# Attention's order of work computed by a list schedule, with the values product in quarters of a chunk

### What does this kernel compute?

```python
xn = _layernorm(x, axis=-1)
# attention
Q = (xn @ WQ + bQ) ...; K = ...; V = ...              # b, h, s, dh
scores = einsum('bhqd,bhkd->bhqk', Q, K) / sqrt(16)
scores = where(causal, scores, -100000.0)
A = softmax(scores, axis=-1)
Z = einsum('bhqk,bhkd->bhqd', A, V)
attn = einsum('bhsd,de->bse', Z, WO) + 16 * bO
# feed-forward with per-batch low-rank terms in W1 and W2
h = gelu(xn @ (W1 + scale * m1).T + b1);  ffn = h @ (W2 + scale * m2).T + b2
out = x + attn + ffn
```

### What was edited?

The rule per step is replaced by a class that walks through time with a duration for each job on each engine, and lays one job at a time: a score or maxima job where its reader would otherwise run dry, else a small job, else values, else what can start first. The values job is cut into four pieces of 128 queries in place of two of 256. The buffers, the sums and the other jobs stay as they were; loops over `ORDER` now go over a flat list, and the input loads and the loads of y hang on the first score job of a step or on a `pv` job.

```diff
 
 NA = sum(pieces[0][1] < CUT for pieces in MAXIMA)
 LEAD = 12
-STEP_COST = 96
-V_LAG = 2
-PRS = V_LAG + 1
-Z_LAG = 3
+PASSES = 4
+PIECES = 4
+PRS = 3
 TURN_LAG = 4
 LOAD_EVERY = 3
 SUM_STEP = 5
@@ -121,62 +120,186 @@
             + [("negate", n + 1, 0)] + lead[:TURN_LAG] + [("turn", n + 1, 0)] + lead[TURN_LAG:])
 
...
-def step_order(n, s):
-    jobs = maxima_jobs(n)[s]
-    half = (len(jobs) + 1) // 2
-    vn, vs = divmod(NS * n + s - V_LAG, NS)
-    values = [("V", vn, vs, piece) for piece in range(2)] if vn >= 0 else [None, None]
-    order = [("S", n, s, 0)] + jobs[:half] + [("S", n, s, 1), values[0], ("S", n, s, 2)] + jobs[half:] + [("S", n, s, 3), values[1]]
-    return [job for job in order if job] + list(step_end(n, s))
...
+class Forecast:
+    COLUMN = 1 / 2400
+    LATE = 0.23
+    SIGNAL = 0.055
+    SCORES_AHEAD = 0.1
+    MAXIMA_AHEAD = 0.3
+    MAXIMA_PULL = 0.02
+    MAXIMA_EARLY = 16
+    def __init__(self):
+        self.order = []
+        self.pe = self.act = self.dve = self.pool = 0.0
+        self.bank = [0.0] * 3
+        self.ring = [0.0] * RING
...
+    @staticmethod
+    def columns(s, piece):
+        c, j = STEPS[s]
+        return PASSES * max(0, CH // PIECES * (piece + 1) - max(CH - width(c, j), CH // PIECES * piece))
+    @staticmethod
+    def reading(unit):
+        return sum(piece[3] / 960 + 0.08 for piece in MAXIMA[unit])
+    def candidates(self):
+        found = {}
+        step = NS * self.scores[self.si][0] + self.scores[self.si][1] if self.si < len(self.scores) else NS * QUADS
+        if self.si < len(self.scores) and self.vi // PIECES > step - PRS:
+            w = width(*STEPS[step % NS])
+            landed = self.landed.get((step // NS, int(step % NS >= FIRST[CB - 1])))
+            if landed is not None:
+                found["S"] = max(self.pe, self.bank[-3] + self.SIGNAL, landed), self.act - (self.pe + w * self.COLUMN + self.LATE)
+        if self.vi < len(self.values):
+            n, s, piece = self.values[self.vi]
+            if NS * n + s < step:
+                start = max(self.pe, self.probs[n, s] + self.SIGNAL)
+                if s in FIRST and piece == 0:
+                    start = max(start, self.kept.get(NS * n + s, 0.0) + self.SIGNAL)
+                found["V"] = start, 0.0
+        if self.mi < len(self.maxima) and self.si > self.due[self.mi] - self.MAXIMA_EARLY:
+            job = self.maxima[self.mi]
+            if job[0] == "M":
+                found["M"] = max(self.pe, self.ring[-RING] + self.SIGNAL), self.dve - (self.pe + 0.43 + self.LATE)
+            elif job[0] == "negate":
+                found["N"] = self.pe, 0.0
+            else:
+                found["N"] = max(self.pe, self.negated[job[1:]], self.bank[-3]) + self.SIGNAL, 0.0
+        if self.rest:
+            job, ready = self.rest[0]
+            found["R"] = max(self.pe, ready + self.SIGNAL, self.bank[-3] + self.SIGNAL if job[0] != "heads" else 0.0), 0.0
+        return found
+    def choose(self):
+        found = self.candidates()
+        free = {name: lag for name, (start, lag) in found.items() if start <= self.pe + 0.03}
+        if "N" in free:
+            return "N", self.pe
+        ahead = {"S": self.SCORES_AHEAD}
+        if "M" in free:
+            ahead["M"] = self.MAXIMA_AHEAD + self.MAXIMA_PULL * (self.si - self.due[self.mi])
+        dry = [(free[name] - ahead[name], name) for name in ahead if name in free and free[name] < ahead[name]]
+        if "R" in free and not dry:
+            return "R", self.pe
+        if dry:
+            return min(dry)[1], self.pe
+        for name in ("V", "S", "M"):
+            if name in free:
+                return name, self.pe
+        start, name = min((start, name) for name, (start, _) in found.items())
+        return name, max(start, self.pe)
+    def lay(self):
+        name, start = self.choose()
+        if name == "S":
+            n, s, h = self.scores[self.si]
+            self.si += 1
+            self.order.append(("S", n, s, h))
+            w = width(*STEPS[s])
+            self.pe = start + w * self.COLUMN
+            begin = max(self.act, self.pe + self.LATE)
+            self.act = begin + 0.05 + w * 0.00085
+            done = begin + 0.175 + w * 0.00083
+            self.bank.append(done)
+            if STEPS[s][1] >= TT * STEPS[s][0] and h % 2 == 1:
+                self.pool = max(self.pool, done + 0.1) + 0.37
+                done = self.pool + 0.05
+            self.probs[n, s] = done
+            if n >= QB and s == SUM_STEP and h == 0:
+                self.rest.append((("sum", n - QB), 0.0))
+        elif name == "V":
+            n, s, piece = self.values[self.vi]
+            self.vi += 1
+            self.order.append(("V", n, s, piece))
+            self.pe = start + self.columns(s, piece) * self.COLUMN
+            if piece == PIECES - 1 and s + 1 in FIRST:
+                c = STEPS[s][0]
+                self.order.append(("pv", n, c))
+                begin = max(self.act, self.pe + self.LATE)
+                self.act = begin + 0.48
+                self.kept[NS * n + s + 1] = begin + 0.6
+                self.rest.append((("z", n, c), begin + 0.6))
+        elif name == "M":
+            job = self.maxima[self.mi]
+            self.mi += 1
+            self.order.append(job)
+            self.pe = start + sum(piece[3] for piece in MAXIMA[job[2]]) * self.COLUMN
+            self.dve = max(self.dve, self.pe + self.LATE) + self.reading(job[2])
+            self.ring.append(self.dve + 0.18)
...
+    def whole(self):
+        while self.si < len(self.scores) or self.vi < len(self.values) or self.rest:
+            self.lay()
+        return self.order
+ORDER = Forecast().whole()
+SC = {job: i for i, job in enumerate(job for job in ORDER if job[0] in ("S", "turn", "z", "sum", "out"))}
+RU = {job: i for i, job in enumerate(job for job in ORDER if job[0] == "M")}
...
 
                     c, j = STEPS[s]
-                    q0, q1 = max(CH - width(c, j), CH // 2 * piece), CH // 2 * (piece + 1)
+                    q0, q1 = max(CH - width(c, j), CH // PIECES * piece), CH // PIECES * (piece + 1)
...
-                    if piece == 1:
+                    if piece == PIECES - 1:
                         ins.then_inc(pv_done, 1)
```

More of the change, by code:

```diff
@@ L121, in maxima_cycle @@
             + [("negate", n + 1, 0)] + lead[:TURN_LAG] + [("turn", n + 1, 0)] + lead[TURN_LAG:])
[L124 to L138, removed]
@@ L141, in chunk_sums @@
[L141 to L162, removed]
@@ L165, in step_order @@
-def step_order(n, s):
-    jobs = maxima_jobs(n)[s]
-    half = (len(jobs) + 1) // 2
-    vn, vs = divmod(NS * n + s - V_LAG, NS)
-    values = [("V", vn, vs, piece) for piece in range(2)] if vn >= 0 else [None, None]
-    order = [("S", n, s, 0)] + jobs[:half] + [("S", n, s, 1), values[0], ("S", n, s, 2)] + jobs[half:] + [("S", n, s, 3), values[1]]
-    return [job for job in order if job] + list(step_end(n, s))
-TAIL = [("V", QUADS - 1, s, piece) for s in range(NS - V_LAG, NS) for piece in range(2)] + [
-    ("pv", QUADS - 1, CB - 1), ("z", QUADS - 1, CB - 1), ("heads", QUADS - 1, CB - 1), ("sum", NCH - 1), ("out", NCH - 1, 0), ("out", NCH - 1, 1)]
@@ L177, with spread @@
-ORDER = [(n, s, step_order(n, s)) for n in range(QUADS) for s in range(NS)] + [(QUADS, 0, TAIL)]
-SC = {job: i for i, job in enumerate(job for _, _, jobs in ORDER for job in jobs if job[0] in ("S", "turn", "z", "sum", "out"))}
-RU = {job: i for i, job in enumerate(job for _, _, jobs in ORDER for job in jobs if job[0] == "M")}
+class Forecast:
[11 more added lines that the diff above has]
+        self.ring = [0.0] * RING
+        self.probs, self.kept, self.negated, self.landed = {}, {}, {}, {(0, 0): 0.0}
+        self.rest = []
+        self.scores = [(n, s, h) for n in range(QUADS) for s in range(NS) for h in range(GH)]
+        self.values = [(n, s, piece) for n in range(QUADS) for s in range(NS) for piece in range(PIECES)]
+        self.maxima, self.due = [], []
+        for n in range(QUADS):
+            self.spread(n)
+        self.si = self.vi = self.mi = 0
+    def spread(self, n):
+        room = [sum(self.columns(s - 2, piece) for piece in range(PIECES)) + GH * width(*STEPS[s]) for s in range(NS)]
+        cycle = maxima_cycle(n)
+        cost = [self.reading(job[2]) if job[0] == "M" else 0.3 for job in cycle]
+        spent, passed, s = 0.0, 0, 0
+        for job, c in zip(cycle, cost):
+            at = (spent + c / 2) / sum(cost) * sum(room)
+            while passed + room[s] <= at:
+                passed, s = passed + room[s], s + 1
+            spent += c
+            if job[1] < QUADS:
+                self.maxima.append(job)
+                self.due.append(GH * (NS * n + s + (at - passed) / room[s]))
+    @staticmethod
[87 more added lines that the diff above has]
+            self.ring.append(self.dve + 0.18)
+        elif name == "N":
+            job = self.maxima[self.mi]
+            self.mi += 1
```

(68 more changed lines are left out.)

### What does the profiler show before the change?

The page is one execution under the profiler, slowest core; times in us unless marked ns, Lnnn a source line. Parts: engine busy times, 40 slices in busy tenths (PEclk is TensorE's granted clock), DMA queues, the critical chain, the costliest instruction groups (busy, mean ns, idle before and its releaser), DMA issues.

```text
span 2263.5 us, 81367 instructions
## 1 busy us (share of the span) xinstructions
PE 2142.7 (95%) x35837; PEld 1327.8 (59%) x35837; DVE 1636.0 (72%) x3244; ACT 1590.0 (70%) x3107; POOL 483.0 (21%) x1073
## 2 busy tenths in 40 slices
PE   4999999999879999999999999999999999999997
PEld 3787888878554555555554555555455555545453
DVE  5435335343658988898888888888888888888850
ACT  3435344443127888888888888888888888888887
POOL 2111110101011222121222313122221312222132
PEclk9999999999999999999999999999999999999999
DMA  6344474422142112112222212222221222221011
GB/s 195 112 132 130 142 145 146 132 75 95 38 85 45 42 37 45 40 43 56 45 53 48 61 40 61 51 50 51 47 63 36 65 51 50 51 45 46 3 61 39
DMA packets 99938, 155.87 MB, mean 69 GB/s; under 512 B 13176, under 2 KB 79936, under 8 KB 99584
## 3 DMA queue, kind: packets, MB, share of 16 engines
q1 hardware_dynamic: 96896, 149.74, 25.5%
q10 hardware_dynamic: 2688, 0.92, 0.2%
HBM read 98.78 MB, written 51.71 MB: 66 GB/s over the span
## 4 chain that ended last, share of the span: by engine, by line
PE 57%; DVE 10%; issue 2%; ACT 2%; POOL 0%; POOLq 0%; ACTq 0%
PE ring L188 19%; PE pv L1069 18%; PE sc L1041 18%; DVE ring L201 6%; DVE mx L199 2%; ACT pr L979 1%; PE sc L1088 1%; PE sc L1106 1%; DVE mx L201 1%; DVE negm L1131 0%; PE sc L1078 0%; PE sc L1097 0%; ACT zt L986 0%; POOLq L843 0%; POOL yo L952 0%
## 5 line engine op out<-in xcount | busy, mean ns | idle before, releaser
L979 ACT ACTIVATE pr<-sc 128x512 f32<-128x512 f32 (+3 forms) x2560 | 1281.7, 537 | 208.1 <-PE sc L1041 153.3
L201 DVE CUSTOM_DVE_ANT_0 ring<-ring,mask 128x640 f32<-128x640 f32 (+2 forms) x976 | 864.3, 911 | 107.2 <-PE ring L188 96.1
L1041 PE MATMUL sc<-qs,ks 99*32 99x512 bf16 (+3 forms) x10240 | 900.7, 350 | 9.8 <-ACT pr L979 3.8
L188 PE MATMUL ring<-ks,qs 96*32 96x512 bf16 (+3 forms) x10576 | 683.1, 337 | 37.4 <-DVE mx L201 25.6
L1069 PE MATMUL pv<-pr,vq 128*17 128x256 f32 (+1 forms) x9216 | 681.6, 368 | 6.4 <-issue 4.3
L199 DVE TENSOR_REDUCE mx<-ring 128x1 f32<-128x768 f32 (+3 forms) x496 | 475.1, 958 | 83.7 <-PE ring L188 80.2
L1041 PEld LDWEIGHTS sc<-qs,ks 99*32 99x32 bf16 x10240 | 288.5, 95 | 273.6 <-ACT pr L979 41.7
L188 PEld LDWEIGHTS ring<-ks,qs 96*32 96x32 bf16 x10576 | 265.5, 96 | 311.0 <-DVE mx L201 111.5
L912 POOL TENSOR_SCALAR_AFFINE_SELECT pr<-pr 128x256 f32<-128x256 f32 x512 | 205.9, 408 | 843.7 <-ACT pr L979 841.5
L1069 PEld LDWEIGHTS pv<-pr,vq 128*17 128x17 f32 x9216 | 258.4, 98 | 145.8 <-issue 24.7
L625 PE MATMUL psVY<-eff,g 128*128 128x256 f32 x1024 | 226.7, 382 | 0.0
(11 more groups left out here) (93 smaller groups left out, 1435.3 us busy)
## 6 DMA issues: line engine op xcount, KB each, us to landing
qk_scr<-parts SPq DMA_DIRECT2D x64, 384.0 KB, 3.3
qs<-qk_scr SPq DMA_DIRECT2D x96, 256.0 KB, 4.1
ks<-qk_scr SPq DMA_DIRECT2D x96, 256.0 KB, 4.1
v_scr<-vp SPq DMA_DIRECT2D x64, 136.0 KB, 2.9
vq<-v_scr SPq DMA_DIRECT2D x16, 544.0 KB, 3.8
x_in<-in_x SPq DMA_DIRECT2D x16, 512.0 KB, 4.0
y<-in_x SPq DMA_DIRECT2D x16, 512.0 KB, 4.6
y_scr<-y SPq DMA_DIRECT2D x16, 512.0 KB, 2.9
```

The source lines that it names most:

```text
L188: ins = pe.matmul(pair[r:r + COLS, at + k1:at + k1 + w], q[0:KROWS, h, t * P + r:t * P + r + COLS], k[0:KROWS, h, k0 + k1:k0 + k1 + w], st ...
L201: ins = nc.vector.tensor_tensor_reduce(out=piece, in0=piece, in1=mask[:, MW - keys:MW], scale=1.0, scalar=NEG, op0=ALU.add, op1=ALU.max, a ...
L979: nc.scalar.activation(pr[h // 2][probs(n, s)][:, h % 2, q0:], sc[i % 3][:, q0:], ACT.Exp).then_inc(sc_done, 1)
L1041: ins = pe.matmul(to[r:r + COLS, q0:], k[:, h, j * P + r:j * P + r + COLS], q[:, h, c * CH + q0:(c + 1) * CH], start=True, stop=True)
```

### How long did it take before?

| | |
|---|---|
| median of 3 runs | 2272.43 us |
| profiled execution | 2265.53 us, span 2263.5 us |
| PE busy | 2142.7 us (95%) |
| DVE busy | 1636.0 us (72%) |
| ACT busy | 1590.0 us (70%) |
| POOL busy | 483.0 us (21%) |

### What happened to the run time?

Change in run time: -2.4%.

The kernel after takes 2216.27 us (median of 4 runs, 2208.35 to 2219.54) against 2270.38 us for the kernel before (4 runs): a ratio of 0.9757 with a 95% interval of 0.9723 to 0.9792, 54 us less. The profiled execution has a span of 2216.3 us against 2263.5 us, 47.2 us less. The profiled execution of the kernel before (2265.53 us) was as quick as the quickest of its four runs, that of the kernel after (2218.16 us) a little slower than its median, so the traces differ by less than the medians.

A forecast was written before the change was run, and what follows sets the result against it. The prediction took TensorE to bound attention: about 98 us a quad over a 92.6 us floor leaves 5.4 us, at most some 81 us on 15 quads. Two thirds of that, 54 us, gives 2218 us, between 2190 and 2260 us.

The forecast's parts named there:

- TensorE bounds attention, and the lost time is waiting, mostly for the ring: Attention, 1400 to 1600 us: TensorE busy 194.8 of 200 us; ring weight loads wait 130 us for VectorE, scores' 22.5 for ScalarE.
- the 20 us that the values waited: Wait of the values in attention, which the prediction put down to the order itself.
- Columns stay the same and ready values fill the gaps: Attention on TensorE: no columns added or removed; ready values fill time when ring or bank is full, removing most waiting.
- Cutting the values product into quarters makes the filler finer: Values product in attention: records go from 72 pieces to 136 a quad at the same columns, giving finer filler.
- The slower end that the prediction named: Values product: each quarter costs 0.05 us beyond its columns, 109 us in all, time about 2327 us; slower had chance 0.09.
- 98 us a quad: Length of an attention quad before the change: 4,184 TensorE records are 2.04 quads, about 98 us each.
- 92.6 us if TensorE never waited: Floor of an attention quad: 88.4 us for scores, values and maxima plus about 4.2 us for small jobs.
- the 5.4 us between the two terms: Part of each attention quad, some 5.4 us, that TensorE spends waiting in program order; at most some 81 us over 15 quads.
- Two thirds of the 5.4 us on each of 15 quads, 54 us: Expected gain in attention: two thirds of at most some 81 us, because real durations scatter, so 54 us.
- The last quad follows ScalarE and gains nothing: Last quad of attention: few maxima left, it follows ScalarE, so only about 15 quads can win.

The follow-up runs named there:

- run 16: Not a run's label: in "the maxima now run 16 score jobs" the word is a verb; the new order lays the maxima 16 score jobs further ahead.

### Why was the prediction right, and where its sum was off?

The main cause: under the old rule, TensorE's in-order program waited before products for the row maxima whose buffer VectorE was still reading. These products go to a ring of two buffers. Between 900 and 2200 us their weight loads waited 130 us for VectorE before the change and 6.5 us after it. A quad, four heads of one batch element, is a sixteenth of attention; its length is read from a mark that VectorE sets twice a quad, and a late quad is the mean of the 11 up to the last mark. When VectorE was made to read half of each piece, with the old order unchanged, a late quad fell from 99.5 to 95.8 us; the change itself brings it to 95.1 us. When the new order was laid with a wrong duration for VectorE's reads, half the true one, the waits came back (170 us) and the kernel took 2317.79 us in place of 2216.27 us.

- **TensorE bounds attention, and the lost time is waiting, mostly for the ring.** Right. The prediction read it from the ranking of the waits. Shortening VectorE's reads in the old order took 3.7 us off a late quad, the change 4.4 us. With the reads short in both, the new order is hardly ahead of the old one: 2198.74 us against 2202.54 us, with overlapping intervals. So what the order wins is mostly the wait for the ring. One reading went beyond the rows: the 20 us that the values waited were put down to the order, but the view shows them as "issue", with no partner named. They fell to 4.2 us with the change.
- **Columns stay the same and ready values fill the gaps.** Right: TensorE is busy 199.5 us in place of 194.8 from 1400 to 1600 us, and the chain of waits from 1400 to 1480 us no longer passes through VectorE, which had 9.8% of it.
- **Cutting the values product into quarters makes the filler finer.** Right, but only together with the order. With the new order and halves the kernel takes 2229.89 us, about 14 us more, with the scores waiting 83.2 us for ScalarE in place of 18.3. With the old rule and quarters it takes 2276.24 us, 8 us more than the kernel before took beside it (2267.77 us). The slower end that the prediction named, 0.05 us for each quarter, did not come: the measured cost was about 8 ns for each added piece. The old order had waits in which more could hide, but under the new order too a quarter holds TensorE for 0.22 us from start to start, half of the 0.44 us of a half before.
- **98 us a quad, and 92.6 us if TensorE never waited.** Both terms were too low. The 98 us was a count of records over 200 us, divided by the records of a mean quad; measured from mark to mark a late quad took 99.5 us. The 92.6 us counted columns alone; with the shorter reads under the new order a late quad still takes 94.6 us, 2.0 us more. What fills these 2 us was not measured. By these traces 4.9 us a quad could be had, in place of the 5.4 us between the two terms.
- **Two thirds of the 5.4 us on each of 15 quads, 54 us.** The size fits, in part by luck. Late quads became 4.4 us shorter, nine tenths of the 4.9 us and more than the 3.6 us that was counted on. In the profiled executions the 15 quads gave 61.3 us, and 14.1 us of it went elsewhere. Of that, 6.5 us is bookkeeping, since the maxima now run 16 score jobs (one head's scores in one step) further ahead and leave those jobs behind the last mark; that leaves about 55 us for the order and its pieces. The other 7.6 us was lost ahead of the first mark, where attention starts, which the prediction did not reckon with.
- **The last quad follows ScalarE and gains nothing.** ScalarE is busy 37.55 of 40 us there before (2200 to 2240 us) and 62.55 of 65 us after (2135 to 2200 us), so it sets the pace in both, as forecast. But the quad gained something: with the new order and halves, which leaves the same 16 score jobs more behind the last mark, that part takes 85.2 us, and with quarters 80.5 us.

What stays open is why the first mark comes 7.6 us later. Where the time goes can be seen: TensorE stands still there three times with no wait recorded, for 4.9, 3.5 and 6.1 us, against twice before the change, for 3.2 and 2.7 us. That is 8.6 us more. Each of these stalls ends about 3 us behind a packet of the queue that carries instructions, so TensorE seems to have waited for its program there; what made the program late was not tested. The longer program is not enough as a reason. The old rule with quarters has just as many instructions, stands still for 7.6 us in all and reaches the first mark at 704.6 us, sooner than the kernel before (706.2 us). The new order with halves has no more instructions than the kernel before and stands still for 10.9 us. Each of these is one trace.

### What carries over to other kernels?

When several engines run through one fixed order and the busiest one shows small waits on several partners, lay the order from measured durations, let the job without a tight partner be the reserve, and cut that job fine enough to fit between the others (here halves in place of quarters cost about 14 us). The durations are the point: with VectorE's halved the same method took 100 us longer, and that is more than it had gained. No other duration was tried. Check them against the start-to-start distances of the trace whenever a job changes. Before building it, shorten the suspected partner's work in the old order: that run says what the waits are worth. Here it took a late quad from 99.5 to 95.8 us, and the change took it to 95.1 us.

### What did the runs show of the hardware?

TensorE's stalls with no recorded wait, where attention starts, come at even distances in instructions. These are lines of the timeline of TensorE (PE), with the idle time before in brackets: first the kernel before, then the kernel after. The stage view of the kernel after between its stalls follows:

```profile
668.35 0.48 PE L188 MATMUL ring<-ks,qs 96*32 96x384 bf16 x1 [3.19 <-issue]
...
679.21 0.48 PE L188 MATMUL ring<-ks,qs 96*32 96x384 bf16 x1 [2.66 <-issue]
```

```profile
668.71 0.59 PE L311 MATMUL ring<-ks,qs 96*32 96x512 bf16 x4 [4.86 <-issue]
...
680.12 0.38 PE L1162 MATMUL sc<-qs,ks 99*32 99x512 bf16 x1 [3.53 <-issue]
...
690.89 0.41 PE L1190 MATMUL pv<-pr,vq 128*17 128x128 f32 x3 [6.08 <-issue]
```

```profile
668.70:680.10 11.40, 7.88 (x128) 5.67 (x128) 5.33 (x7) 4.97 (x11) 1.22 (x3) 0.73 1.04 162
680.10:690.88 10.78, 4.69 (x127) 3.95 (x127) 4.24 (x7) 3.71 (x7) 2.04 (x5) 0.89 0.71 93
```

From stall to stall there are 128 matmuls and 128 weight loads, 256 instructions (127 and 127 in the second, with a record or two missing), while the DMA engines are busy 1.04 and 0.71 of the time. The kernel before has 128 and 128 between its stalls at 668.35 and 679.21 us. The pages of the profile point the same way. Their queue named "instruction" (packets, MB, share) reads so before and after:

```profile
q8 instruction: 281, 4.60, 0.9%
```

```profile
q8 instruction: 345, 5.65, 1.2%
```

TensorE has 71,674 matmuls and weight loads before and 88,058 after, which is 280 and 344 blocks of 256, and the queue moved 281 and 345 packets. A packet of this queue also stands ahead of the end of each of the five stalls: in windows of 0.5 us, one from 665.0 and one from 676.0 us before, and from 665.0, 677.0 and 687.5 us after. TensorE goes on about 3 us behind each. So these stalls read as waits for the next block of instructions. What made the blocks late is argued and not shown: it looks like the input loads, which fill the DMA engines there, but no run took those loads away. The Trainium skill, "Runtime: NRT & Kernel Launch", section "Instruction fetch mechanics", says that instructions are refilled in blocks of 256 and that the cost of crossing a boundary is "mostly hidden". The counts agree with blocks of 256. The cost was not hidden in this stretch of the kernel after, with stalls of 3.5 to 6.1 us.

TensorE's busy shares were poor judges of the distance to its limit. Its share of the span went from 95 to 96% while the span fell by 47 us; a modelled end can cover a gap, as where a record of 0.39 us stood for 0.22 us of work. The Trainium skill, "Perfetto Trace Analysis", section "Identifying the Most-Contended Engine", also calls matmul busy time a poor measure and recommends, beside another, the busy share of weight loads. Here that share is a guide only in part (all from 1400 to 1600 us, with the length of a late quad). With the values in quarters it rose as the quad got shorter: 63% with the new order from the wrong duration (102.8 us), 67% with the old rule (100.1 us), 78% after the change (95.1 us). With halves it did not: 54% before (99.5 us), 53% with the new order (96.6 us), 63% with the old rule and short reads (95.8 us). And from halves to quarters under the old rule it rose from 54 to 67% while the quad became no shorter. The start-to-start distances and the marks were what told.
